# One loop over the 96 pairs of six layers, and another order of the same work, in an adaLN attention kernel with a six-layer local-attention FFN stack

## The chip, the cores and the metric

The kernel runs on one core of a Trainium2 chip. The metric is the device time in microseconds (us). The kernel before takes 3627.0 us, the median of three runs (3613.74, 3627.0 and 3627.95).

## What is computed

The input is 16 sequences of 256 tokens with 128 channels, in float32. A conditioning vector per sequence gives shifts, scales and gates. The first half is one causal attention block with a layer norm; it takes a small part of the time. The second half is a stack of six layers, each a local attention with 16 heads of 64 channels and a gated FFN:

```
for i in range(DEPTH):                       # 6 layers
    x = attn_layer(shift_tokens(x), Wqkv[i], q_scale[i], k_scale[i], Wo[i]) + x
    x = ffn_layer(shift_tokens(x), ln_g[i], ln_b[i], W1[i], b1[i], W2[i], b2[i]) + x
```

attn_layer multiplies by Wqkv (128 x 3072), normalises q and k per head, scales and rotates them, and lets each window of 32 tokens attend to itself and the window before; then come the softmax, the product with v and the projection by Wo (1024 x 128). ffn_layer is a layer norm, a product with W1 (128 x 682), a * gelu(gate), and a product with W2 (341 x 128). shift_tokens moves the second half of the channels by one token. The result is x + gb * (stack's output).

## The kernel before

A sequence of 256 tokens is a *pair*: two tiles (s = 0 and 1) of 128 tokens. The stack works on pairs in a software pipeline. Pair number q counts through all layers, q = L * 16 + f, so there are 96. In frame q each engine does the attention's first steps for pair q, the softmax and outputs for pair q-1, and the projection's rest and the FFN for pair q-2 (and q-3).

The steps by name, with their engine and line, are these. TensorE: x_turn (1025) transposes a tile of x; chunk c (1029 for the four q and k chunks, 1032 for the two v chunks) makes 512 columns of x @ Wqkv in PSUM bank c % 2; turn c (1040) transposes a rotated chunk; sims (1052 and 1059: 8 mask matmuls and 128 small ones) makes the scores; p_turn (1067) transposes the probabilities; outputs (1080, 128 small matmuls) multiplies by v; project (1087) multiplies by Wo; ffn_x_turn (1093), ffn_centred (1099), ffn_gates and ffn_values (1103, 1106), ffn_h_turn (1111) and ffn_down (1117) are the FFN. ScalarE: square (560), t_copy (568), the logarithm and exponential of first_guess (573, 575), v_copy (582), exps (586), pt_copy (591), o_copy (596), y_copy (602 to 604), and the FFN's copies, squares and gelu (608 to 626). VectorE: products (803) multiplies a chunk by the layer's rotary table, which frees the PSUM bank for chunk c + 2; norms, guard, newton (810 to 826); maxima, shifted, sums, inverses (830 to 849); update, ffn_gate, ffn_value, ffn_out (856 to 876). GpSimd: rotary_sum (421), rotate (429), normalise (435), ffn_gated (453), load_x (407), new_tables (412, two instructions a layer), and small FFN steps. SP issues DMAs: bands (316) copies v into windows (8 DMAs for tile 0, 10 for tile 1), and load_qk, load_v, load_wo, load_w1, load_w2 fetch the next layer's weights, each into the one buffer there is, once the last reader in the layer before is done.

Within an engine the order is written out by hand, in the function frame of each engine. Between engines, counting semaphores are waited for; a wait's value is a function of q. The function stream calls frame. Per layer it writes out frames 0, 1 and 2, runs frames 3 to 14 in a Fori loop of 12 passes, and writes out frame 15; three frames of tail follow the last layer. In the written-out frames every wait's value is a constant. In the loop q is a register, and the values are worked out by register instructions on each engine's queue (as at line 1154). Line 223 is the loop.

The tables of two layers fit into the buffer tables. Layer 0's are made ahead of the stack, and those of layer L + 1 in frame 2 of layer L.

Of the kernel before, what the change touches and what calls it, by code (L numbers as in the profile page):

```python
# [12 lines left out]
P = 128  # L13
# [15 lines left out]
KQ = 4  # L29
AHEAD = 3  # L30
# [8 lines left out]
CR = 4  # L39

# [4 lines left out]
def build(nc, a_x, a_wq, a_wk, a_wv, a_wo, f_wqkv, f_qs, f_ks, f_wo, f_g, f_b, f_w1, f_b1, f_w2, f_b2,  # L45
          c_in, wmod, ident_in, masks_in, center_in, rope_in, out):
    with ExitStack() as ctx:
# [57 lines left out]
        tables = sb("tables", [P, 2, 4, TPB, DH])  # L105
# [111 lines left out]
        def stream(eng, frame):  # L217


            def layer_frames(L):  # L220
                for f in range(AHEAD):
                    frame(L * B + f, f, L)
                with eng.Fori(0, B - 1 - AHEAD) as j:
                    frame(L * B + j + AHEAD, j + AHEAD, L)
                frame(L * B + (B - 1), B - 1, L)

            for L in range(DEPTH):
                layer_frames(L)
            for f in range(AHEAD):
                frame(DEPTH * B + f, f, DEPTH)  # L230

        def has(back, f, L):

            if not isinstance(L, int) or not isinstance(f, int):
                return True
            return f >= back if L == 0 else (L < DEPTH or back > f)

        def edge(f, L, at):

            return isinstance(f, int) and f == at and not (isinstance(L, int) and L == DEPTH)  # L240

        def tile_at(f, back, s):

            return (f - back) % B * TPB + s if isinstance(f, int) else (f - back) * TPB + s
# [4 lines left out]
        def _(sp):  # L249
# [71 lines left out]
            def layer_loads(L):  # L321
                q = L * B
                if L == 0:
# [3 lines left out]
                    for f in range(AHEAD):  # L327
                        bands(q + f, 0)
                        bands(q + f, 1)
                else:  # L330
# [4 lines left out]
                    bands(q + 1, 0)  # L335
                    sp.wait_ge(f_hab, q * 2 + CR)
# [6 lines left out]
                with sp.Fori(AHEAD, B - 1) as j:  # L343
                    bands(q + j, 0)
                    bands(q + j, 1)
# [30 lines left out]
        def _(pool):  # L376
# [24 lines left out]
            def load_x(q, s, f, back, L):  # L401

                pool.wait_ge(xT_done, q * 2 + (s + CR))
                if not (isinstance(L, int) and L == 0) or (isinstance(f, int) and f - back == B):
                    pool.wait_ge(f_fin, q * 2 + (s + 1 - NT + CR))
                pool.sem_inc(xs_begun, 1)
                nc.gpsimd.tensor_copy(xs[:], x[:, at_tile(tile_at(f, back, s)), :].rearrange("p a d -> p (a d)")).then_inc(xs_ready, 1)

            def new_tables(L):
                for i, scale in ((2, qsb), (0, ksb)):  # L410
                    row = scale[:, L:L + 1, :].to_broadcast([P, 2 * TPB, DH])
                    nc.gpsimd.tensor_tensor(tables[:, L % 2, i:i + 2].rearrange("p a t d -> p (a t) d"),
# [24 lines left out]
            def ffn_rstd(q):  # L437
                pool.wait_ge(f_ss, q + (1 + CR))
                nc.gpsimd.tensor_tensor(vaf[:], ssf[:], eps[:, 0:TPB], ALU.add).then_inc(f_var, 1)
                pool.wait_ge(f_var, q + (1 + CR))  # L440
                pool.wait_ge(f_hab, q * 2 + CR)
                nc.gpsimd.tensor_tensor(rsf[:], vaf[:], neg_half[:, 0:TPB], ALU.pow).then_inc(f_rstd, 1)

            def ffn_residual(q, L):
                pool.wait_ge(x_upd, q * 2 + (2 + CR))
                pool.wait_ge(f_fin, q * 2 + CR)
                nc.gpsimd.tensor_tensor(xb[:], xf[:], b2all[:, L:L + 1, :].to_broadcast([P, TPB, D]), ALU.add).then_inc(f_xb, 1)
# [7 lines left out]
            def frame(q, f, L):  # L455
                new, one, two = has(0, f, L), has(1, f, L), has(2, f, L)
                if one:
                    rotate(q - 1, 1, 0)
# [5 lines left out]
                if new:  # L464
                    rotary_sum(q, 0, 1)
                    load_x(q, 1, f, 0, L)
                    rotary_sum(q, 0, 2)
                    rotary_sum(q, 0, 3)
                    load_x(q + 1, 0, f, -1, L)
                    rotate(q, 0, 0)  # L470
                if two:
                    ffn_rstd(q - 2)
                if new:
                    rotate(q, 0, 1)
                if one:
                    normalise(q - 1, 1)
                if two:
                    ffn_residual(q - 2, L - 1 if isinstance(f, int) and f < 2 else L)
                if new:
                    rotary_sum(q, 1, 0)  # L480
                    rotary_sum(q, 1, 1)
# [842 lines left out]
```

## Time and profile before

| | |
|---|---|
| median of three runs | 3627.0 us |
| time of the profiled execution | 3617.7 us |
| its span, first to last instruction | 3615.9 us |
| TensorE matmuls busy | 3365.9 us (93%) |
| VectorE / ScalarE / GpSimd busy | 2702.8 / 2418.2 / 2469.9 us (75%, 67%, 68%) |
| instructions in the profile | 157969 |

Busy time is the union of an engine's instructions. A busy TensorE is not one at its peak, since matmuls overlap and their ends are modelled. Setup and the first attention block take the first 274 us of the span; the stack follows.

### The profile page before, as it was taken

To read this page: it belongs to the slowest core of one execution; us is meant where nothing else is said; L and a number is where in the kernel's file an instruction comes from. 1 tells how busy PE (TensorE), PEld (TensorE's weight loads), DVE (VectorE), ACT (ScalarE), POOL (GpSimd) and SP (SyncE) were. 2 spreads that over 40 slices of the span, in tenths; PEclk is the share of its full clock that TensorE was granted. 3 is DMA by queue.
4 is the path that set the end of the run, shared out by engine and by line. 5 is a ranking of instruction groups with operands and counts; after the bars stand their busy time and mean duration, and the time that the engine had idled before them with its cause. 6 is when DMAs were issued, how large, how long until landed. Compare 5 with 4: busy or idle time off the path is not lost.

```text
span 3615.9 us, 157969 instructions
## 1 busy us (share of the span) xinstructions
PE 3365.9 (93%) x64546; PEld 2409.6 (67%) x64546; DVE 2702.8 (75%) x3954; ACT 2418.2 (67%) x4545; POOL 2469.9 (68%) x2110
## 2 busy tenths in 40 slices
PE   5558999999999999999999999999999999999996
PEld 3335676766767776677776677776677776677775
DVE  5657777777777777777777777777777777777774
ACT  2336777766677776677776777776677766677774
POOL 1217777777777777777777777777777777677773
PEclk8779999999999999999999999999999999999998
DMA  3002222222222232222222222223222223222221
GB/s 98 12 16 65 57 55 61 58 74 72 57 63 56 55 83 73 57 54 62 58 68 77 59 62 55 59 68 83 56 55 64 55 55 87 60 60 59 55 62 50
DMA packets 148245, 220.22 MB, mean 61 GB/s; under 512 B 31013, under 2 KB 48563, under 8 KB 148025
## 3 DMA queue, kind: packets, MB, share of 16 engines
q1 hardware_dynamic: 148026, 217.08, 22.4%
q8 instruction: 164, 2.69, 0.3%
q14 instruction: 55, 0.45, 0.0%
HBM read 24.01 MB, written 4.21 MB: 8 GB/s over the span
## 4 chain that ended last, share of the span: by engine, by line
PE 84%; DVE 7%; issue 4%; ACT 3%; POOL 1%; DVEq 0%; SPq 0%; DMA 0%; ACTq 0%; POOLq 0%
PE gp L1029 16%; PE po L1080 11%; PE zp L1087 10%; PE gp L1032 9%; PE simp L1059 7%; PE tp L1040 7%; PE po L1067 5%; DVE prod L803 5%; PE gp L1103 4%; PE gp L1106 3%; PE zp L1117 3%; PE tp L1111 2%; PE simp L1052 2%; PE zp L1099 2%; ACT sq L560 2%
## 5 line engine op out<-in xcount | busy, mean ns | idle before, releaser
L421 POOL TENSOR_TENSOR rsum<-prod 128x512 f32<-128x512 f32 x768 | 975.7, 1275 | 393.7 <-DVE prod L803 382.8
L803 DVE TENSOR_TENSOR prod<-gp,tables 128x1024 f32<-128x1024 f32 x768 | 930.7, 1219 | 73.5 <-ACT sq L560 50.4
L429 POOL TENSOR_TENSOR rsum<-rsum,rn 128x1024 f32<-128x1024 f32 x384 | 726.2, 1902 | 291.8 <-DVE rn L826 291.8
L1029 PE MATMUL gp<-wqkv,yT 128*128 128x512 f32 x1536 | 808.8, 609 | 23.0 <-issue 7.4
L560 ACT ACTIVATE sq<-gp 128x512 f32<-128x512 f32 x768 | 460.1, 599 | 135.8 <-PE gp L1029 134.1
L1040 PEld LDWEIGHTS tp<-ident,rsum 128*128 128x128 f32 x3072 | 361.7, 142 | 268.9 <-issue 132.7
L435 POOL TENSOR_TENSOR pr<-pr,pinv 128x1024 f32<-128x1024 f32 x192 | 365.3, 1903 | 186.6 <-DVE pinv L849 179.0
L1040 PE MATMUL tp<-ident,rsum 128*128 128x128 f32 x3072 | 472.8, 277 | 6.2 <-POOL rsum L429 3.7
L1080 PEld LDWEIGHTS po<-pT,vw 64*64 64x64 f32 x24576 | 382.2, 135 | 123.0 <-issue 111.4
L810 DVE TENSOR_REDUCE n<-sq 128x16 f32<-128x1024 f32 x384 | 464.1, 1209 | 0.0
L1080 PE MATMUL po<-pT,vw 64*64 64x32 f32 x24576 | 407.1, 220 | 34.0 <-issue 33.8
L568 ACT ACTIVATE qT<-tp 128x512 f32<-128x512 f32 x384 | 233.2, 607 | 248.5 <-PE tp L1040 248.4
L1087 PEld LDWEIGHTS zp<-wo,oT 128*128 128x128 f32 x3072 | 365.6, 192 | 26.4 <-DVE x L876 1.1
L1087 PE MATMUL zp<-wo,oT 128*128 128x128 f32 x3072 | 381.6, 277 | 0.7 <-DVE x L876 0.7
L1032 PE MATMUL gp<-wqkv,yT 128*128 128x512 f32 x768 | 377.3, 600 | 2.5 <-DVE prod L803 1.2
L568 ACT ACTIVATE kT<-tp 128x512 f32<-128x512 f32 x384 | 228.3, 595 | 150.1 <-PE tp L1040 147.5
L1059 PE MATMUL simp<-kT,qT 64*32 64x64 f32 x24576 | 284.9, 225 | 20.8 <-issue 20.7
L1059 PEld LDWEIGHTS simp<-kT,qT 64*32 64x32 f32 x24576 | 279.0, 105 | 33.9 <-issue 23.6
L586 ACT ACTIVATE pr<-pr 128x1024 f32<-128x1024 f32 x192 | 203.1, 1058 | 119.1 <-DVE pr L836 119.1
L864 DVE SCALAR_TENSOR_TENSOR hg<-gp,rsf,bias 128x341 f32<-128x341 f32 x192 | 110.1, 573 | 223.6 <-PE gp L1103 219.8
L1029 PEld LDWEIGHTS gp<-wqkv,yT 128*128 128x128 f32 x1536 | 233.1, 191 | 50.8 <-issue 26.1
L830 DVE TENSOR_REDUCE nmax<-simp 128x16 f32<-128x1024 f32 x192 | 234.4, 1221 | 14.3 <-PE simp L1059 11.1
(242 smaller groups left out, 5087.1 us busy)
## 6 DMA issues: line engine op xcount, KB each, us to landing
vw<-v SPq DMA_DIRECT2D x1152, 128.0 KB, 2.3
vw<-v SPq DMA_DIRECT2D x576, 64.0 KB, 2.0
wqkv<-in_L_ffn_Wqkv SPq DMA_DIRECT2D x24, 256.0 KB, 3.1
wqkv<-in_L_ffn_Wqkv SPq DMA_DIRECT2D x6, 512.0 KB, 3.7
wo<-in_L_ffn_Wo SPq DMA_DIRECT2D x24, 128.0 KB, 3.0
x<-in_L_attn_x SPq DMA_DIRECT2D x4, 512.0 KB, 8.0
out<-x SPq DMA_DIRECT2D x4, 512.0 KB, 4.4
x<-in_L_ffn_W SPq DMA_DIRECT2D x1, 2046.0 KB
```

What stands on the lines that cost most here:

```text
L421: nc.gpsimd.tensor_tensor(rsum[:, c].rearrange("p (h x d) -> p h x d", x=2, d=DH // 2), straight, crossed[:, :, ::-1, :], ALU.add).then_in ...
L429: nc.gpsimd.tensor_tensor(both, both, rn[:, 2 * i * HPC:(2 * i + 2) * HPC, None].to_broadcast([P, 2 * HPC, DH]), ALU.mult).then_inc(rot_do ...
L560: nc.scalar.activation(sq[:, c], G[c % 2], ACT.Square).then_inc(sq_done, 1)
L568: nc.scalar.activation(dst, T.rearrange("p (c t) -> p c t", c=4), ACT.Copy).then_inc(t_copied, 1)
L803: nc.vector.tensor_tensor(prod[:, c % 2].rearrange("p (w h d) -> p w h d", w=2, d=DH), G[c % 2][:, None, :].to_broadcast([P, 2, CH]).rearr ...
L810: nc.vector.tensor_reduce(n2[:, 2 * i * HPC:(2 * i + 2) * HPC], sq[:, 2 * i:2 * i + 2].rearrange("p c (h d) -> p (c h) d", d=DH), AX.X, AL ...
L1029: last = mm(G[c % 2], yT[:, s, 0:P], wqkv[:, CHUNK_COL[c]:CHUNK_COL[c] + CH], start=True, stop=True)
L1032: last = mm(G[c % 2].rearrange("p (c d) -> p c d", d=DH), yT[:, s, 0:P], heads, start=True, stop=True)
L1040: last = nc.tensor.transpose(T[:, i * P:(i + 1) * P], rsum[:, c, i * P:(i + 1) * P], ident[:])
L1059: last = mm(SIM[ab][w * WIN:(w + 1) * WIN, c * BAND:(c + 1) * BAND], qT[head, c, w * WIN:(w + 1) * WIN], kT[head, c, keys:keys + BAND], st ...
L1080: last = mm(PO[ab][to:to + DH, col], vw[rows, s, w, pair * DH:(pair + 1) * DH], pT[rows, pair, w * WIN:(w + 1) * WIN], start=True, stop=Tr ...
L1087: last = mm(Z[:, 0:D], oT[:, c, :], wo[:, c, :], start=(c == 0), stop=(c == PAIRS - 1))
```

## The change

1. Stream. Frames -1, 0 and 1 are written out, one Fori loop runs over q = 2 to 94 (93 passes, across the layers), and frames 95, 96 and 97 are written out. Each pair's work now ends in frame q + 2.

```
-AHEAD = 3
+AHEAD = 2
+LOADED = 3
+WO_LOADS = 64
+FR = CR + NT
-            def layer_frames(L):
-                for f in range(AHEAD):
-                    frame(L * B + f, f, L)
-                with eng.Fori(0, B - 1 - AHEAD) as j:
-                    frame(L * B + j + AHEAD, j + AHEAD, L)
-                frame(L * B + (B - 1), B - 1, L)
-
-            for L in range(DEPTH):
-                layer_frames(L)
-            for f in range(AHEAD):
-                frame(DEPTH * B + f, f, DEPTH)
+            for q in range(-1, AHEAD):
+                frame(q)
+            with eng.Fori(AHEAD, DEPTH * B - 1) as q:
+                frame(q)
+            for q in range(DEPTH * B - 1, DEPTH * B + AHEAD):
+                frame(q)
+        def layer_of(p):
+            return p // B if isinstance(p, int) else (p >> 4).with_bounds(min_val=0, max_val=DEPTH - 1)
+        def tile_at(p, s):
+            return p % B * TPB + s if isinstance(p, int) else (p & (B - 1)) * TPB + s
```

2. What depended on the frame's place in the layer now depends on a register. Waits for weights stand in every frame, the rotary tables of all layers are kept, and f_fin (the output of the FFN) starts higher so that load_x can wait for it in every frame.

```
-        tables = sb("tables", [P, 2, 4, TPB, DH])
+        tables = sb("tables", [P, DEPTH, 4, TPB, DH])
...
-            new_tables(0)
+            for L in range(DEPTH):
+                new_tables(L)
             pool.wait_ge(x_full, B)
-            pool.sem_inc(xs_begun, 1)
-            nc.gpsimd.tensor_copy(xs[:], x[:, 0, :]).then_inc(xs_ready, 1)
             stream(pool, frame)
...
-                                        tables[:, L % 2, at:at + 2, s, None, :].to_broadcast([P, 2, HPC, DH]),
+                                        tables[:, at_tile(L), at:at + 2, s, :].rearrange("p l w d -> p (l w) d")[:, :, None, :].to_broadcast([P, 2, HPC, DH]),
...
+                    pe.wait_ge(wq_in[3], layer_of(q) * 16 + 16)
                     chunk(q, 0, 3)
```

SP keeps its loop per layer (LOADED instead of AHEAD) and waits once more, for f_hgb, before it loads W1.

3. Order. These are the orders of one steady frame, on TensorE. Two numbers behind a name are tile and part; `'` is pair q-1, `''` pair q-2, `'''` pair q-3, `+` pair q+1.

```
before: chunk 0,0 | h_turn''' 1 | down''' 0 | chunk 0,1 | turn' 1,0 | down''' 1 | chunk 0,2 | turn' 1,1 | project'' 1 |
  turn' 1,2 | chunk 0,3 | ffn_x_turn'' | turn' 1,3 | p_turn' 0 | chunk 0,4 | x_turn 1 | chunk 0,5 | sims' 1 | centred'' |
  outputs' 0 | gates'' 0 | values'' 0 | turn 0,0 | chunk 1,0 | turn 0,1 | chunk 1,1 | turn 0,2 | gates'' 1 | p_turn' 1 |
  turn 0,3 | chunk 1,2 | values'' 1 | project' 0 | chunk 1,3 | x_turn+ 0 | sims 0 | h_turn'' 0 | chunk 1,4 | chunk 1,5 | outputs' 1
after:  turn' 1,1 | chunk 0,3 | project'' 1 | turn' 1,2 | chunk 0,4 | ffn_x_turn'' | turn' 1,3 | p_turn' 0 | centred'' |
  chunk 0,5 | sims' 1 | x_turn 1 | gates'' 0 | values'' 0 | turn 0,0 | x_turn+ 0 | chunk 1,0 | turn 0,1 | chunk 1,1 |
  outputs' 0 | gates'' 1 | turn 0,2 | values'' 1 | chunk 1,2 | turn 0,3 | chunk 1,3 | project' 0 | chunk 1,4 | p_turn' 1 |
  chunk 1,5 | sims 0 | h_turn'' 0 | chunk+ 0,0 | h_turn'' 1 | chunk+ 0,1 | down'' 0 | outputs' 1 | turn 1,0 | chunk+ 0,2 | down'' 1
```

After, on the others. The two halves of first_guess are now separate calls (log, exp), and the exponential also waits for rn_done.

```
ScalarE: square 0,0 | exps' 0 | square 0,1 | t_copy' 1,0 | o_copy'' 1 | square 0,2 | square 0,3 | t_copy' 1,1 | t_copy' 1,2 |
  ffn_y_copy'' | log, exp 0 | t_copy' 1,3 | ffn_squares'' | v_copy 0 | pt_copy' 0 | y_copy 1 | t_copy 0,0 | square 1,0 |
  t_copy 0,1 | square 1,1 | exps' 1 | y_copy+ 0 | t_copy 0,2 | o_copy' 0 | square 1,2 | t_copy 0,3 | square 1,3 | gelu'' |
  v_copy 1 | log, exp 1 | h_copy'' 0 | pt_copy' 1 | h_copy'' 1
VectorE: norms 0,0 | products 0,2 | update'' 1 | norms 0,1, guard 0 | products 0,3 | newton 0 | ffn_gate'' 0 | ffn_value'' 0 |
  maxima' 1, shifted' 1 | products 1,0 | products 1,1 | ffn_gate'' 1 | ffn_value'' 1 | sums' 1, inverses' 1 | products 1,2 |
  products 1,3 | norms 1,0 | norms 1,1 | update' 0 | guard 1 | maxima 0 | newton 1 | shifted 0 | ffn_out'' 0 | products+ 0,0 |
  sums 0 | products+ 0,1 | inverses 0 | ffn_out'' 1
GpSimd: rotary_sum' 1,3 | rotate' 1,0 | rotate' 1,1 | rotary_sum 0,0 | normalise' 0 | rotary_sum 0,1 | residual'' | rotate 0,0 |
  rstd'' | load_x+ 0 | rotary_sum 0,2 | rotary_sum 0,3 | load_x+ 1 | rotate 0,1 | rotary_sum 1,0 | rotary_sum 1,1 |
  normalise' 1 | rotary_sum 1,2 | gated'' 0 | gated'' 1
```

The waits that guard shared buffers (t_copied for the transposes' PSUM bank, sub_done for the scores', o_copied for the outputs') move from the step functions into TensorE's frame, and some are waited for twice.

## Rows read from the trace of the kernel before

**Rows 1.** The page's first part: busy time, share of the span, instructions.
```profile
PE 3365.9 (93%) x64546; PEld 2409.6 (67%) x64546; DVE 2702.8 (75%) x3954; ACT 2418.2 (67%) x4545; POOL 2469.9 (68%) x2110
```

**Rows 2.** Windows: stretch, length, busy us (instructions) of PE, PEld, DVE, ACT, POOL, clock, DMA.
```profile
274.05:368.24 94.19, 82.98 (x1588) 56.17 (x1592) 70.00 (x90) 59.09 (x109) 68.41 (x54) 0.98 0.25 65
368.24:3499.44 3131.20, 3043.53 (x60628) 2185.90 (x60617) 2408.09 (x3276) 2208.56 (x4004) 2295.62 (x1919) 1.00 0.24 63
3499.44:3615.90 116.46, 87.68 (x1750) 66.00 (x1736) 64.52 (x91) 59.86 (x103) 53.41 (x47) 0.89 0.20 53
```

**Rows 3.** Windows of ten loop pairs in each layer: sum and mean of the six.
```profile
sum 2024.28, PE 1996.43 PEld 1434.34 DVE 1592.44 ACT 1455.33 POOL 1509.48; mean PE 332.74 PEld 239.06 DVE 265.41 ACT 242.56 POOL 251.58
```

**Rows 4.** Windows of single pairs of layer 2: two at the border, the loop's exit.
```profile
1398.38:1432.73 34.35, 33.10 (x688) 24.19 (x678) 26.09 (x36) 24.31 (x45) 25.21 (x21) 1.00 0.31 87
...
1468.32:1507.20 38.88, 35.49 (x688) 24.56 (x678) 26.51 (x36) 24.25 (x44) 25.16 (x21) 0.96 0.20 53
...
1844.00:1877.12 33.12, 32.92 (x689) 23.89 (x678) 26.29 (x36) 24.31 (x45) 25.16 (x21) 1.00 0.23 60
```

**Rows 5.** TensorE's waits (total us, times, longest): 1507 to 1844, then 1362 to 1507.
```profile
PE gp L1103 <- DVE prod L803: 2.0, 10, 0.2
PE gp L1029 <- issue: 1.8, 10, 0.2
...
PE po L1080 <- issue: 4.3, 4, 1.3
```

**Rows 6.** DMA queues (packets, MB, share): 1320 to 1510, then 1510 to 1844.
```profile
q8 instruction: 27, 0.44, 1.0%
...
q1 hardware_dynamic: 12480, 19.67, 22.3%
```

**Rows 7.** The chain of waits (start, us, what), inside one loop pair.
```profile
1643.29 2.00 PE po L1080 x128
1645.29 0.77 PE gp L1103 x2
1646.06 0.57 PE gp L1106 x2
1646.64 0.44 PE tp L1040 x4
...
1648.05 0.60 ACT sq L560
...
1648.77 1.24 DVE prod L803
...
1655.52 0.86 PE gp L1029 x2
...
1656.49 0.34 PE simp L1052 x8
1656.83 1.28 PE simp L1059 x85
...
1662.31 0.18 issue
1662.48 1.12 PE gp L1029 x2
```

**Rows 8.** The timeline of ScalarE in that loop pair: the value copy.
```profile
1641.93 1.02 ACT L582 ACTIVATE v<-gp 128x1024 f32<-128x1024 f32 x1
```

**Rows 9.** Line 1154's instructions: count, shortest/median/longest ns, first and last start.
```profile
L1154 PEldq FUSED_REGOPS  x72: 37/42/42, 358.0 to 3488.9; - x72
L1154 PEldq EVENT_SEMAPHORE  x6: 51/51/51, 267.0 to 3003.3; - x6
```

**Rows 10.** Line 412's instructions, the rotary tables.
```profile
L412 POOL TENSOR_TENSOR tables<-rope,ksb x6: 722/727/899, 260.6 to 2552.1; 128x256 f32<-128x256 f32 x6
```

**Rows 11.** Line 316's issues, and the page's line on their landing.
```profile
L316 SPq DMA_DIRECT2D vw<-v x108: 469/595/612, 1544.5 to 1835.2; - x108
...
vw<-v SPq DMA_DIRECT2D x1152, 128.0 KB, 2.3
```

More of the change, by code:

```diff
@@ L453, in ffn_gated, with frame @@
                 nc.gpsimd.tensor_tensor(hm[:, s], ha[:, s], gg[:, s], ALU.mult).then_inc(f_hm, 1)
[L455 to L456 removed]
+            def frame(q):
+                ahead, new, one, two = (has(q + 1), has(q), has(q - 1), has(q - 2))
                 if one:
+                    rotary_sum(q - 1, 1, 3)
                     rotate(q - 1, 1, 0)
@@ L626, in ffn_h_copy, with frame @@
                 nc.scalar.activation(hT[:, s, :], T[:, 0:3 * P], ACT.Copy).then_inc(f_hTc, 1)
-            def frame(q, f, L):
-                new, one, two, three = (has(k, f, L) for k in range(4))
+            def frame(q):
+                ahead, new, one, two = (has(q + 1), has(q), has(q - 1), has(q - 2))
                 if new:
                     square(q, 0, 0)
-                if three:
-                    ffn_h_copy(q - 3, 1)
                 if one:
@@ L663, in frame @@
                     t_copy(q, 0, 1)
+                    square(q, 1, 1)
+                if one:
+                    exps(q - 1, 1)
+                if ahead:
+                    y_copy(q + 1, 0)
+                if new:
+                    t_copy(q, 0, 2)
                 if one:
                     o_copy(q - 1, 0)
-                if new:
-                    square(q, 1, 1)
-                    t_copy(q, 0, 2)
-                if two:
-                    ffn_gelu(q - 2)
                 if new:
@@ new lines, in frame @@
+            def frame(q):
+                ahead, new, one, two = (has(q + 1), has(q), has(q - 1), has(q - 2))
+                if one:
+                    pe.wait_ge(t_copied, (q - 1) * (2 * KQ) + (5 + CR))
+                    turn(q - 1, 1, 1)
+                if new:
+                    pe.wait_ge(prod_done, q * (2 * KQ) + (2 + CR))
+                    pe.wait_ge(wq_in[3], layer_of(q) * 16 + 16)
+                    chunk(q, 0, 3)
+                if two:
+                    if has(q - 3):
+                        pe.wait_ge(f_fin, (q - 3) * 2 + (2 + FR))
+                    else:
+                        pe.wait_ge(x_upd, (q - 2) * 2 + (1 + CR))
```

436 lines of the change are left out of this document (238 added, 198 removed).

## The prediction

> **What bounds the kernel now.** I read the page first: TensorE is busy 93% of the span and no other engine is above 75% [rows 1]. So the chain of waits can hardly leave TensorE, and I asked next how long one pair of tiles takes. The marks are the starts of the value copies (ScalarE, line 582) of each pair; the windows cut there give 94.19 us of fill (three pairs, the third the first pass through a loop), 91 pairs in 3131.20 us (34.41 each) and 116.46 us from there to the end [rows 2]. Before the first mark lie 274.05 us of setup. The granted clock is 1.00 in the long window, the upper of its two levels, so it is no term of the sum.
>
> The 34.41 is a mean of two unlike kinds. In each layer ten pairs lie between marks inside the Fori loop: 2024.28 us for 60 pairs, 33.74 each [rows 3]. The others lie in frames that are written out (four per layer), or in the first pass through a loop: 34.35 to 38.88 us in layer 2, whereas the pair in which the loop is left takes 33.12 [rows 4]. From 3131.20 I take 2024.28 and five pairs of 33.12; 941.3 us are left for 26 pairs, 36.2 each. They do the same arithmetic as a loop pair.
>
> The waits tell why. Ten loop pairs have TensorE idle for 2.0 us on VectorE's products and 1.8 us on "issue" (nothing that the profile shows); four border pairs have 4.3 us of "issue" before the output matmuls, in four pieces [rows 5], and about as much before the similarity matmuls. These are the two places where 256 short instructions stand in a row. The DMA view shows what runs only there: 27 transfers on the instruction queue q8 (0.44 MB, so 16 KB each) in the 190 us at one border, none in the 334 us of loop that follow, where the copies' queue is the only one [rows 6]. I read this as TensorE's code being fetched while it is first passed, too slowly for the dense stretches, and staying on chip while a loop repeats. 27 transfers for about five frames are 5.4 blocks of 16 KB for each.
>
> **The change part by part.**
>
> *One loop for all layers.* Frames q = 2 to 94 become one body. Of the 91 pairs, the 26 of 36.2 us become loop pairs. If the order were as now, the 91 would take 91 x 33.74 = 3070.3, 60.9 us less. The fill of 94.19 (its third pair, 35.80, is the first pass, fetched in both kernels) and the 116.46 behind the loop I leave as they are.
>
> *The new order inside a frame.* TensorE's matmuls are the same. How low can a pair go? At the exit of the loop, 33.12 us with 32.92 busy [rows 4]; in the loop 33.27 busy [rows 3] and about 0.4 idle. The floor is thus about 32.9. A loop pair loses 0.18 at the branch, which comes just behind the outputs, and 0.26 on the chunk that follows it (1.12 against 0.86); at ffn_gates(1) it waits for the square and the products of the chunk before, 1.96 us from 1648.05 to 1650.01, with only two transposes and a chunk beside them [rows 7]. In the new order outputs(q-1,0) (2.00 us) stands inside that chain, so its wait goes; the branch comes behind ffn_down (0.67) and a chunk, where TensorE has work queued.
>
> What is late next? I laid the new order out by hand with the durations of that chain and of ScalarE's copies [rows 7, 8]. Two places are tight. (a) From chunk(q,0,5) to turn(q,0,1) ScalarE has v_copy 1.02, pt_copy 1.02, y_copy 0.20 + 0.27 + 0.27 and t_copy 0.60; y_copy waits for nothing new, t_copy for turn(q,0,0). TensorE has sims 1.62, x_turn 0.11, gates 0.77, values 0.57, turn 0.44, x_turn 0.11, chunk 0.86 = 4.5 us; t_copy is through at 4.2. Slack 0.3. (b) From ffn_values(0) to ffn_values(1) VectorE has gate and value (0.57 each, the first begun earlier), maxima, shifted and two products, done some 5.6 us on; TensorE has 5.9 us (turn, x_turn, chunk, turn, chunk, outputs, gates, turn). Slack 0.3 again. The others came out at 0.4 to 3 us. So I expect no stall that repeats, but none of these slacks excludes one; bounds 0 and 1 us a pair, taken 0.
>
> *More waits, from registers.* By my count of the code TensorE's frame has 79 waits where it had 63, five kinds of them on a layer number worked out from q. One register operation takes 0.042 us on TensorE's queue, a wait of its own 0.051 [rows 9]. 16 x 0.093 = 1.5 us a pair is the upper bound, were nothing queued ahead; 0 is the lower. A wait ahead of a 0.86 us chunk is covered by it, as those of today are (no idle time but the branch's). I take 0.1. Cover is thin only behind outputs and sims. VectorE's products now find their table through a register too, two or three times 0.04 us each, beside an engine that is busy 265.4 of 337.4 us in ten pairs [rows 3]: nothing, or part of (b).
>
> *Pair time.* 32.9 + 0.2 (the branch, kept at what it costs today, though it may be covered) + 0.1 = 33.2. 91 x 33.2 = 3021.2, against 3131.2: **-110.0 us**.
>
> *Tables.* GpSimd now makes the rotary tables of all six layers before it copies the first x tile. It is in order, and TensorE's first transpose waits for that copy: it starts right behind the second of two tables. Ten more at 0.73 us [rows 10] put 7.3 us on the path: **+7.3**. The later layers' tables were off the path, so nothing comes back.
>
> *Loads.* SP's loop is unchanged but for one more wait. bands(q,1) starts when outputs(q-1,1) is done; ten DMAs of 0.595 us to issue and 2.3 to land [rows 11] are 8.3 us, and v_copy(q+1,0) waits for them. Behind that outputs TensorE now has 10.4 us until v_copy could start, 12.8 before. Slack 2.1: nothing. Layer weights: the next wqkv is asked for behind bands(q,0), by my layout some 5 us ahead of its first chunk; nothing, or a few us in each of five layers.
>
> *Tail.* The last pair's chain (attention, projection, FFN, the final scaling) fills the last 83 us, and it stays. One frame fewer holds it, but each step waits for the one before: 0, give or take 4.
>
> Sum: -110.0 + 7.3 = -102.7. The profiled execution took 3617.7 us, so 3515.0. The runs' median is 3627.0, from which the same sum gives 3524.3. I forecast between them, **3520**.
>
> [...] The loop rows show no fetch in the ten passes and branches of that window [rows 6]. [...]
>
> **The rivals.**
> A, the forecast: pairs of 32.9 to 33.5 us, 3488 to 3543.
> B, only the borders go and the new order has as many small waits as the old one: 33.74 a pair, -60.9 + 7.3, 3564 by the profiled run. For it: slacks of 0.3 us with register work on every engine. Against it: the two named losses of rows 7 are taken away.
> C, **slower by a late engine**: ScalarE at place (a) is late each frame. It decides when v_copy to t_copy slip by more than the slack 0.3 plus the 1.13 us between 33.2 and the break-even, (3131.2 - 7.3) / 91 = 34.33. Were one more 1.02 us copy and its handovers in that path, 34.9 a pair: 91 x 34.9 - 3131.2 + 7.3 = +52, 3670. Against it: ScalarE is busy 242.6 of 337.4 us only [rows 3].
> D, **slower by fetching**: the longer body doesn't stay on chip, and each pair costs what a border pair does, 36.2: +163.0 + 7.3, 3788. Against it: 5.4 blocks already stay, and the additions are some 30 to about 1,340 matmuls and weight loads a frame [rows 1].
> E, the border loss has another cause (layer loads, bursts on the DMA queues) and stays at 26 pairs: only 0.54 x 91 = 49 less, 3576. Against it: the fill's and loops' first passes, without weight loads, lose the same.
>
> **Chances.** A 0.62, B 0.20, C 0.06, D 0.05, E 0.05, and 0.02 for pairs under 32.9. 0.5% (18 us) is about what a measurement of this kernel can tell from no change: faster than 3609 holds A, B, E and a little of the rest, 0.88; within it 0.04; slower 0.08. A range from 3478 (pairs of 32.8) to 3597 (pairs of 34.0, from the median) leaves out C, D and little more.
>
> **What would show it.** Right: q8 transfers only at start, first pass and end, a fifth of the 164 of before; marks of line 582 equally spaced at 33.2 us from q = 3 to 94, without steps every 16; TensorE busy about 95%; "issue" before outputs and sims gone but for a few; the first xs copy near 268.7 us. Wrong: q8 transfers in every pass (D); an idle time of turn(q,0,1) on ScalarE or of ffn_values(1) on VectorE that repeats over 90 times (B, C); longer pairs around every sixteenth (E); v_copy waiting for a DMA.

## The result, and the profile after

The changed kernel takes **3465.9 us** (median of four runs, 3465.2 to 3467.4), against 3627.5 for the kernel before on the same chip (four runs): a ratio of 0.9564, with a 95% interval of 0.9543 to 0.9585. It is 162 us faster, where 107 were forecast (3520), and lies 12 us below the range given (3478 to 3597). Its profiled execution took 3466.2 us, with a span of 3464.4. One kernel among the experiments (e4) took 3459.5.

The busy line of the page after [rows 1]:

```profile
PE 3295.8 (95%) x64545; PEld 2420.1 (70%) x64545; DVE 2657.1 (77%) x3954; ACT 2427.6 (70%) x4543; POOL 2461.7 (71%) x2109
```

The same three stretches after, cut at the value copies of pairs 0, 3 and 94, now line 580 [rows 2]:

```profile
283.68:374.28 90.60, 83.76 (x1516) 55.80 (x1523) 68.34 (x90) 58.91 (x111) 66.27 (x54) 0.96 0.26 67
374.28:3345.49 2971.21, 2971.21 (x60624) 2194.03 (x60616) 2364.83 (x3276) 2218.17 (x4005) 2282.82 (x1912) 1.00 0.25 65
3345.49:3464.40 118.91, 89.56 (x1809) 69.56 (x1793) 63.33 (x88) 60.46 (x101) 54.65 (x48) 0.86 0.20 52
```

In the long window TensorE is busy for its whole length, to the hundredth of a microsecond. The 91 pairs take 32.65 us each, at borders between layers as elsewhere. The difference of 151.6 us between the two profiled executions is made up like this: +9.6 ahead of the first mark, -3.6 in the fill, -160.0 in the 91 pairs, +2.4 behind them. Pairs of 33.2 were forecast; 0.55 x 91 = 50 us is nearly the whole miss.

The DMA queues of the page after, the answer to the first line of [rows 6]:

```profile
q8 instruction: 26, 0.43, 0.1%
```

That is 26 transfers in the whole execution, where the kernel before had 164. The two costliest waits of any engine between 400 and 3300 us after (us in total, times, longest) [rows 5]. None is TensorE's own:

```profile
POOL rsum L424 <- DVE rn L834: 380.0, 178, 2.5
ACT qT L564 <- PE tp L1046: 365.0, 355, 1.2
```

The other engines wait for TensorE or for each other; no idle time of TensorE shows in this stretch.

The clearest lines are those at ffn_gates(1), where the old order loses time [rows 7]. TensorE's timeline before (start, us, operation, and in brackets the idle time ahead of it):

```profile
1647.84 0.66 PE L1040 MATMUL tp<-ident,rsum 128*128 128x128 f32 x4
1648.33 1.02 PE L1029 MATMUL gp<-wqkv,yT 128*128 128x512 f32 x2
1649.19 0.66 PE L1040 MATMUL tp<-ident,rsum 128*128 128x128 f32 x4
1650.05 0.84 PE L1103 MATMUL gp<-w1c,yTf 128*128 128x341 f32 x2 [0.20 <-DVE prod L803]
```

And after:

```profile
1652.47 1.02 PE L1036 MATMUL gp<-wqkv,yT 128*128 128x512 f32 x2
1653.43 2.07 PE L1084 MATMUL po<-pT,vw 64*64 64x32 f32 x128
1655.43 0.84 PE L1107 MATMUL gp<-w1c,yTf 128*128 128x341 f32 x2
1656.11 0.60 PE L1046 MATMUL tp<-ident,rsum 128*128 128x128 f32 x4
1656.54 0.74 PE L1110 MATMUL gp<-w1c,yTf 128*128 128x341 f32 x2
```

Outputs (L1084, 2.07 us) now fill the time in which VectorE makes two products (2.34 us from 1653.89). The lines also show how a wait hides in busy time. From the start of a turn to the start of what follows it are 0.43 us when nothing is late (1656.11 to 1656.54), and 0.86 at 1649.19 before. So 0.43 us were lost there, of which the bracket shows 0.20. The rest stands as "busy": the turn's own row, 0.66 us from 1647.84, ends 0.17 us after the chunk behind it has begun, and such ends are modelled. So the full busy time after doesn't by itself exclude short waits.

### The profile page after: what moved, and what is told of

It is laid out like the page before. It is cut to its first block and busy times, and to the rows that moved or that the text cites. A ratio compares the mean times of both kernels' runs of the same rounds, so it can differ in the third digit from the quotient of the medians.

```text
span 3464.4 us, 162598 instructions
## 1 busy us (share of the span) xinstructions
PE 3295.8 (95%) x64545; PEld 2420.1 (70%) x64545; DVE 2657.1 (77%) x3954; ACT 2427.6 (70%) x4543; POOL 2461.7 (71%) x2109
## 5 line engine op out<-in xcount | busy, mean ns | idle before, releaser
L811 DVE TENSOR_TENSOR prod<-gp,tables 128x1024 f32<-128x1024 f32 x768 | 920.0, 1218 | 33.2 <-ACT sq L556 21.8
L1036 PE MATMUL gp<-wqkv,yT 128*128 128x512 f32 x1536 | 799.5, 603 | 2.1 <-DVE prod L811 1.4
L1046 PEld LDWEIGHTS tp<-ident,rsum 128*128 128x128 f32 x3072 | 369.0, 142 | 162.9 <-ACT qT L564 64.7
L1091 PEld LDWEIGHTS zp<-wo,oT 128*128 128x128 f32 x3072 | 375.4, 193 | 92.9 <-issue 92.3
L1084 PEld LDWEIGHTS po<-pT,vw 64*64 64x64 f32 x24576 | 376.7, 135 | 88.9 <-issue 77.4
L1039 PE MATMUL gp<-wqkv,yT 128*128 128x512 f32 x768 | 401.0, 604 | 3.3 <-DVE prod L811 3.3
L1084 PE MATMUL po<-pT,vw 64*64 64x32 f32 x24576 | 398.3, 220 | 3.9 <-issue 3.9
L1064 PEld LDWEIGHTS simp<-kT,qT 64*32 64x32 f32 x24576 | 277.6, 105 | 11.2 <-issue 1.0
L1036 PEld LDWEIGHTS gp<-wqkv,yT 128*128 128x128 f32 x1536 | 239.6, 191 | 36.4 <-DVE hg L872 18.6
L844 DVE TENSOR_TENSOR pr<-simp,nmax 128x1024 f32<-128x1024 f32 x192 | 235.1, 1224 | 11.5
L580 ACT ACTIVATE v<-gp 128x1024 f32<-128x1024 f32 x192 | 196.7, 1024 | 60.5 <-PE gp L1039 47.1
```

What stands on the lines that cost most here:

```text
L811: nc.vector.tensor_tensor(prod[:, c % 2].rearrange("p (w h d) -> p w h d", w=2, d=DH), G[c % 2][:, None, :].to_broadcast([P, 2, CH]).rearr ...
L1036: last = mm(G[c % 2], yT[:, s, 0:P], wqkv[:, CHUNK_COL[c]:CHUNK_COL[c] + CH], start=True, stop=True)
L1039: last = mm(G[c % 2].rearrange("p (c d) -> p c d", d=DH), yT[:, s, 0:P], heads, start=True, stop=True)
L1046: last = nc.tensor.transpose(T[:, i * P:(i + 1) * P], rsum[:, c, i * P:(i + 1) * P], ident[:])
L1064: last = mm(SIM[ab][w * WIN:(w + 1) * WIN, c * BAND:(c + 1) * BAND], qT[head, c, w * WIN:(w + 1) * WIN], kT[head, c, keys:keys + BAND], st ...
L1084: last = mm(PO[ab][to:to + DH, col], vw[rows, s, w, pair * DH:(pair + 1) * DH], pT[rows, pair, w * WIN:(w + 1) * WIN], start=True, stop=Tr ...
```

## The experiments

The marks are the starts of the value copies, as above; "pairs" are the intervals inside the loop. Beside e1 to e4 the kernel before took 3615.0 us in the median, where it had taken 3627.5 beside the change; the pair time of 32.65 is the same in the traces of after, e1 and e4, so the arguments go by pair times. e3, e5 to e11, e14 and e16 are single runs. The first theory: (1) TensorE's code is fetched only when it is first passed, (2) the order's gain is cover for one wait and for the branch, (3) the added waits and the slacks cost next to nothing. The rival throughout is that the loop and the order can't be told apart, or that one of them does nothing.

**e1, the new order with the borders written out again.**

```
-            for q in range(-1, AHEAD): frame(q)
-            with eng.Fori(AHEAD, DEPTH * B - 1) as q: frame(q)
+            frame(-1)
+            for L in range(DEPTH):
+                for f in range(3): frame(L * B + f)
+                with eng.Fori(L * B + 3, L * B + B - 1) as q: frame(q)
+                frame(L * B + B - 1)
```

> The changed kernel's order, with frames written out at the layer borders as before (0, 1, 2 and 15 of each layer, 12 passes in each loop). Theory (the borders cost because TensorE's code is fetched there): the inner pairs stay at 32.65 us, the 26 border pairs cost some 2.5 us more each, as 36.2 against 33.74 did before: about 3466 + 65 = 3531 us, and some 150 transfers on q8. Rival (the borders cost because of the weight loads, which the new order bears better): 3466 us, all pairs near 32.65.

Measured: 3494.0 us, ratio 0.9662 (0.9643 to 0.9681). Pairs in the loops 32.65; the others 32.2 to 36.9. From the page of e1, and TensorE's waits from 1360 to 1500:

```profile
q8 instruction: 165, 2.70, 0.3%
```

```profile
PE simp L1067 <- issue: 2.1, 1, 2.1
PE zp L1035 <- issue: 2.0, 1, 2.0
PE po L1087 <- issue: 1.0, 2, 0.5
```

The transfers and the "issue" are back wherever frames are written out, while after, with the same weight loads, has no longer pair. So the border loss comes with the written-out code (of the 165 transfers 134 lie between 400 and 3379 us; of the 26 of after none between 432 and 3379). But under the new order borders cost 28 us, not the 65 expected. Five borders are worth 33.5 us in the 95 intervals between marks (their mean is 32.92 against 32.57), and the time ahead of them and behind takes 6 back. A part of a border's price is the clock, by windows cut at the marks: six of the 26 border pairs of before had a granted clock of 0.95 or 0.96 (a mean: the clock records of this trace, as of every other here, hold 1.00 and 0.50 and nothing between) and took 37.9 us in the mean, the other 20 at 1.00 took 35.7. In e1 two had 0.95, at 36.9 and 36.4 us; the other 24 took 33.7. [Rows 4] show one of the six, 38.88 us at 0.96, in which TensorE had stood idle for 2.1 us on "issue" ahead of the last similarity matmuls (to 1487.62); the windows 1489:1490 and 1490:1491 have 0.50.

**e2, the old order in one loop.** stream, the layer waits, the tables and f_fin as in the change; the four frames in the order of before.

> The old order, in one loop over all layers, with the weight waits in every frame and the tables of all layers made ahead. Theory (loop and order act apart): pairs of 33.74 us as in the old inner loops, so 3617.7 - 60.9 + 9.6 (tables) = 3566 us. Rival 1 (the loop alone gives the 32.65): about 3466 us. Rival 2 (register waits are dear where the order has little slack): pairs of 34.1 or more, over 3600 us.

Measured: 3606.7 us, ratio 0.9976 (0.9965 to 0.9987). The borders are gone (31 transfers on q8), but the pairs take 34.10 where the old loops had 33.74 [rows 3]. TensorE's waits in ten of them:

```profile
PE gp L1093 <- DVE prod L794: 3.1, 10, 0.3
PE gp L1019 <- DVE prod L794: 3.0, 10, 0.3
PE gp L1019 <- issue: 2.7, 10, 0.3
```

0.61 us a pair on the products and 0.27 on "issue", where [rows 5] has 0.2 and 0.18 on their lines. The starts of TensorE's blocks tell where the 0.35 is lost. At gates(1) the wait is 0.11 longer, but the two blocks behind it give that back. 0.28 stand ahead of chunk(q,0,2), in each pair compared, and 0.09 at the branch. That chunk waits for VectorE's products(q,0,0), which follow ffn_out and the point where VectorE's own loop closes. The chunk and those products, first in before, then in e2:

```profile
1666.60 1.12 PE L1029 MATMUL gp<-wqkv,yT 128*128 128x512 f32 x2
1668.89 1.13 PE L1019 MATMUL gp<-wqkv,yT 128*128 128x512 f32 x2 [0.30 <-DVE prod L794]
```

```profile
1665.31 1.23 DVE L803 TENSOR_TENSOR prod<-gp,tables 128x1024 f32<-128x1024 f32 x1 [0.21 <-issue]
1667.61 1.23 DVE L794 TENSOR_TENSOR prod<-gp,tables 128x1024 f32<-128x1024 f32 x1 [0.48 <-issue]
```

The total met the second rival (over 3600 us). Of the 61 us expected from the loop only 8 came: in the profiled executions the 26 written-out pairs gave 51 back, and 27 on the other 65 pairs, 10 us ahead of the first mark and 4 behind the last took 41 away. So the gain isn't a loop that brings most and an order that adds to it. By e1 and e2 the loop is worth 8 us with the old order and 28 with the new; the order 121 with the borders and 141 with the one loop (by medians; the two ways add up to 149, not 162, since they start from the 3615.0 of before).

**e3, a body of two frames.** One pass of the loop does frames 2j + 2 and 2j + 3; the order is that of the change.

> The changed kernel with two frames in each pass of the loop (46 passes), so that the body is some 11 blocks of 16 KB instead of 5.5. Theory (a body stays on chip only while it fits): each pass is fetched anew, some 500 transfers on q8, and pairs cost 2.5 to 3.5 us more: 3466 + 93 x 2.5 to 3.5 = 3700 to 3790 us. Rival (a loop of any length stays, or the fetch is hidden): 3466 us within 5.

Measured: 3863.7 us, pairs of 34.2 to 41.4, 37.1 in the mean. The page, and TensorE's waits from 1360 to 1728:

```profile
q8 instruction: 622, 10.19, 1.2%
```

```profile
PE simp L1065 <- issue: 13.7, 10, 2.2
PE tp L1047 <- issue: 11.2, 4, 3.4
```

The same ten pairs as a window; the third number from the end is the granted clock:

```profile
1360.00:1728.00 368.00, 341.59 (x6656) 250.27 (x6654) 258.67 (x359) 243.97 (x440) 250.72 (x210) 0.96 0.24 63
```

Less the 26 of after, that is some 13 transfers in each of 46 passes. The edit changes nothing else, so a body that isn't fetched again (one transfer in the 92 passes of after from 366 us on) and one whose every pass brings 13 are 4.4 us a pair apart, where 2.5 to 3.5 were expected. A block is 16 KB here too (10.19 MB in 622). That the one body stays on chip and the other doesn't is how I read these counts; between some 5.4 blocks and some 11 no length was run. TensorE is idle for 2.6 us of a pair, and its granted clock is 0.96 where after has 1.00. By my estimate 0.04 of 36.8 us, some 1.5 us a pair, is the clock; what the fetches cost without it isn't shown. My rival D was a real danger, one frame away.

**e4, the tables of later layers made later.** GpSimd makes those of layers 1 to 3 behind frame -1 and those of 4 and 5 behind frame 0; VectorE waits for all ahead of its loop.

```
-            for L in range(DEPTH):
-                new_tables(L)
+            new_tables(0)
...
+                for L in {-1: (1, 2, 3), 0: (4, 5)}.get(q, ()): new_tables(L)
```

> The changed kernel with layer 0's tables alone made ahead of the first x copy; those of layers 1 to 3 follow frame -1 on GpSimd, those of 4 and 5 frame 0. Theory (the ten extra table instructions are on the start path and nowhere else): the first value copy comes 7 to 9 us earlier, and the end with it: 3466 - 8 = 3458 us. Rival (GpSimd, now late for the fill's rotary sums, gives it back): 3463 to 3466 us.

Measured: 3459.5 us (3454.8 to 3460.6, four runs), ratio 0.9563 (0.9548 to 0.9579). The first mark comes at 277.45 instead of 283.68, 6.2 us earlier where 7 to 9 were expected; the third pair of the fill takes 34.4 instead of 33.2. By the medians this kernel is 6.4 us below the change, but the two ratios to the kernel before are the same (0.9563 and 0.9564), so only the earlier mark is shown.

**e5, outputs(q-1,0) out of the chain.** In the change, on TensorE alone:

```
+                if one: outputs(q - 1, 0)      # ahead of chunk(q, 1, 0)
                 chunk(q, 1, 0) | turn(q, 0, 1) | chunk(q, 1, 1)
-                if one: outputs(q - 1, 0)
                 ffn_gates(1)
```

> The changed kernel with outputs(q-1,0) moved from behind chunk(q,1,1) to ahead of chunk(q,1,0), nothing else. Theory (the block of 2 us inside the chain of chunk, square and products is what took the old order's wait at gates(1) away): from the end of chunk(q,1,0) to gates(1) there are then 1.4 us of work and 2.05 us of chain, and values(1) follows the second products; 0.65 to 0.9 us more a pair, 3466 + 60 to 84 = 3526 to 3550 us, with an idle time before gates or values in every pair. Rival (TensorE's small hidden waits elsewhere take it up): under 0.2 us a pair, below 3485 us.

Measured: 3589.6 us, pairs of 33.90: +1.25, more than the 0.65 to 0.9 expected. TensorE's only wait in ten pairs:

```profile
PE gp L1107 <- DVE prod L811: 9.3, 10, 0.9
```

**e6, the branch behind the outputs.** TensorE's last three steps of the frame (turn 1,0, chunk+ 0,2, down'' 1) become the first of the next, so the loop closes behind outputs(q-1,1). The order of instructions stays.

> The changed kernel with TensorE's loop closed right behind outputs(q-1,1), where the old order had it; turn 1,0, chunk 0,2 and down 1 open the next pass, and their order stays. Theory of the prediction (the branch costs 0.18 and the chunk behind it 0.26 when the queue is empty behind the dense block): up to 0.44 us a pair, 3484 to 3507 us. Rival (the branch is covered there too, and the old 0.4 had another cause): 3466 us within 5.

Measured: 3488.1 us, pairs of 32.90: +0.25, of which the trace shows 0.18 as idle:

```profile
PE tp L1046 <- issue: 1.8, 10, 0.2
```

**e7, sixty more waits.** Three more waits on loaded weights, their values worked out from q, ahead of each chunk and turn on TensorE.

> The changed kernel with 60 more waits a frame on TensorE's queue, three ahead of each chunk and turn, all on semaphores long reached, with register values. Theory (TensorE's queue runs ahead of the array, so such instructions are covered): pairs stay at 32.65, 3466 us within 5. By the prediction's rate of 0.1 us for 16 waits: +0.4 a pair, 3501 us. Upper bound, nothing covered: 60 x 0.093 = 5.6 us a pair, 3985 us.

Measured: 3484.0 us, pairs of 32.88: +0.23, or 0.004 us a wait (in the trace 32 of the 60 are instructions of their own), with no idle time of TensorE between 400 and 3300 us but 0.5 us in two waits for a load of wqkv. The trace does show the queue ahead of the matmuls, as by 0.43 us at ffn_down, whose weight loads start at 1711.75 and whose matmuls at 1712.18. The theory (3466) and the prediction's rate (3501) both missed, one on each side; the upper bound (3985) is far off. At this rate the 16 waits of the change are worth under 0.1 us.

**e8, ScalarE late at place (a).** Two more copies of 0.6 us ahead of t_copy(q,0,0).

> The changed kernel with two more copies of 512 columns (0.6 us each) on ScalarE ahead of t_copy(q,0,0), the place (a) that the prediction called tight with a slack of 0.3 us. Theory (the slack is as laid out): 1.2 - 0.3 = 0.9 us more a pair, 3466 + 84 = 3550 us, the idle time before turn(q,0,1). Rival 1 (the slack is larger than laid out): less, 3466 us if it is over 1.2. Rival 2 (a cause elsewhere on ScalarE is late too): over 1.2 a pair, above 3578 us.

Measured: 3495.7 us, pairs of 32.92: +0.27. That is rival 1. ScalarE's busy time grew by 112.4 us, 1.17 a pair, so 0.9 of it found room.

**e9, the tables at a fixed address.** e2 with the products of every layer reading tables[:, 0:1].

> Old order in one loop as in e2, but VectorE's products all read the table of layer 0, at an address without a register (so the later layers compute with the wrong table; nothing else is left out). e2's pairs are 34.09 us where the old inner loops had 33.74. Theory: the 0.35 comes from the table's address, which VectorE's queue works out ahead of each of the eight products in the chain that TensorE waits for: pairs of 33.75 to 33.85, TensorE's idle time on VectorE's products back from 0.61 to 0.35 us a pair, total about 3580. Rival: it comes from the layer waits on TensorE's queue or the changed shape of the loads: pairs stay at 34.05 to 34.10, total about 3606.

Measured: 3604.2 us, pairs of 34.04, 0.05 less than e2. The idle time did go down, at gates(1) from 0.31 to 0.20 us and ahead of chunk(q,0,2) from 0.30 to 0.13 (VectorE's gap before those products from 0.48 to 0.31), but TensorE's blocks are then later elsewhere, 0.11 us of it ahead of x_turn(q+1,0). So the table's address is most of the added wait for the products, and yet only 0.05 of the pair. The rest is what the rival names, and no run splits it further.

**e10 to e12, the two moves in the old order.** From e2: e10 moves outputs(q-1,0) behind chunk(q,1,1) and o_copy one step on; e11 moves TensorE's outputs(q-1,1) to the start of the next frame, so that the branch comes behind chunk(q,1,5); e12 does both.

> Old order in one loop as in e2, with one move on TensorE: outputs(q-1,0) from ahead of gates(0) to behind chunk(q,1,1), and the copy behind it on ScalarE one step later. Theory: the order's gain is mainly cover for the chain from chunk(q,1,0) to gates(q-2,1). Low end: the 0.61 us of idle time that the trace of e2 shows goes: pairs of 33.45 to 33.5. High end: the mirror of e5, 1.25 less: 32.85. I expect 33.3, total about 3535. Rival: another wait is right behind and takes its place (the transposes waiting for ScalarE's copies): pairs of 33.8 to 34.1.

> Old order in one loop as in e2, but TensorE's loop closes behind chunk(q,1,5) instead of behind outputs(q-1,1); the order of the instructions is the same. Theory: the branch costs 0.24 (from e6) to 0.44 us behind a dense block and nothing behind two large chunks: pairs of 33.65 to 33.85, idle time on 'issue' from 0.26 to under 0.05 us, total about 3577. Rival: TensorE waits for VectorE's products later in the frame anyway and the time comes back there: pairs of 34.0 to 34.1.

> Old order in one loop with both moves, outputs(q-1,0) in the chain and the branch behind chunk(q,1,5). If the two moves are independent and are all of the order's gain, pairs come to the 32.65 us of the change: total about 3475. By the idle times of e2 alone (0.61 and 0.26) they come to 33.2, total about 3525. By e5 and e6 (1.25 and 0.24) they come to 32.60. I expect 33.0, so that some 0.35 is left for the rest of the order (transposes moved away from each other, centred ahead of the chunk).

Measured: e11 3565.7 us, pairs of 33.66 (-0.43, as expected: 0.27 of "issue" and what stood behind it; the 0.28 ahead of chunk(q,0,2) stays). e10 3832.7 us, pairs of **36.54**, and e12 3788.6 (ratio 1.0483, 1.0435 to 1.0532), pairs of 36.08, where 33.3 and 33.0 were expected. The move that is worth 1.25 us in the new order costs 2.4 in the old one. TensorE's waits in e10, in a little under ten pairs:

```profile
PE po L1057 <- ACT oT L586: 10.1, 9, 1.1
PE gp L1019 <- DVE hg L855: 9.0, 9, 1.0
PE gp L1019 <- DVE prod L794: 3.0, 10, 0.3
PE tp L1030 <- POOL rsum L420: 3.0, 9, 0.3
```

The 2 us of outputs had stood where they covered three other things: the gate on VectorE that frees chunk(q,1,0)'s bank, GpSimd's rotation before turn(q,0,0), and, by being early, the copy that p_turn(q-1,1) needs. My low rival for e10 (a wait right behind takes its place) came true, at a price beyond both ends.

**e13 to e16, with the neighbours moved too.** From e12: VectorE's gate(0) and value(0) ahead of maxima and shifted, its sums and inverses behind value(1); ScalarE's exps behind square(q,1,1); p_turn(q-1,1) behind chunk(q,1,3). e14 is e13 with outputs(q-1,0) at its old place. e15 and e16 are e13 and e14 with GpSimd's normalise(q-1,1) behind rotary_sum(q,1,1), and its gated products behind rotary_sum(q,1,2).

> e12 (old order in one loop, outputs(q-1,0) in the chain, branch covered; pairs of 36.08 us) with the neighbours adapted as in the change: VectorE's gate and value of tile 0 ahead of maxima and shifted, its sums and inverses behind value(1); ScalarE's exps one step behind square(q,1,1); TensorE's p_turn(q-1,1) behind chunk(q,1,3). Theory: outputs(q-1,0) covered three waits where it stood, which e12 shows per pair as 1.12 (the copy of the outputs before p_turn), 1.01 (gate before chunk(q,1,0)) and 0.33 us (the rotation before turn(q,0,0)); with the neighbours adapted all three go, and the wait for the products too: pairs of 33.0 to 33.3, total about 3515. Rival: the gain of the order isn't to be had from this part of the frame: pairs stay at 33.6 or more, 3560.

> e13 with outputs(q-1,0) left at its old place ahead of gates(0), everything else as in e13. Theory: the neighbours by themselves give nothing, since the wait for the products at gates(1) is still there: pairs of 33.6 to 33.7 as in e11, total about 3565, and e13 minus this is what outputs in the chain is worth (0.4 to 0.6 us a pair). Rival: the neighbours are the gain: pairs of 33.0 to 33.3 here too.

> e13 (38.5 us a pair) with GpSimd's order adapted too: normalise(q-1,1), which stood ahead of residual and rotary_sum(q,1,0) and waited 8.9 us there for inverses that now come later, goes behind rotary_sum(q,1,1), and the gated products behind rotary_sum(q,1,2), as in the change. Theory: with the step moved on all four engines the waits named in e13 go, and outputs in the chain pays: pairs of 33.0 to 33.3, total about 3515. Rival: some other in-order queue has a new wait, since the rest of each engine's frame is still in the old order: pairs of 33.6 to 36.5.

> e14 (38.3 us a pair, outputs(q-1,0) at its old place) with the same change of GpSimd's order as e15. Theory: pairs of 33.6 to 33.8, the wait for the products at gates(1) remains, total about 3565; e15 minus this is what outputs in the chain is worth, 0.4 to 0.6 us. Rival: these orders of VectorE, ScalarE and GpSimd carry the gain: 33.0 to 33.3.

Measured: e13 4035.9 us (ratio 1.1157), pairs of 38.69; e14 4005.5, pairs of 38.28; e15 3902.1 (ratio 1.0780), pairs of 37.25; e16 3875.6, pairs of 36.90. All four are misses. GpSimd's timeline in e14:

```profile
1702.19 1.90 POOL L426 TENSOR_TENSOR pr<-pr,pinv 128x1024 f32<-128x1024 f32 x1 [8.91 <-DVE pinv L841]
```

VectorE's inverses had moved, GpSimd's normalise had not, and everything behind it in GpSimd's order stood for 8.9 us. With that moved too (e15), ScalarE's and VectorE's other steps are still in the old order, and TensorE waits elsewhere, in e15 for instance 1.49 us before p_turn:

```profile
1701.64 1.09 PE L1058 MATMUL po<-ident,pr 128*128 128x128 f32 x8 [1.49 <-POOL pr L426]
```

These four don't say what outputs in the chain is worth in a good order. They say that a part of the new order doesn't work without the rest.

**e17, both moves undone in the new order.** The edits of e5 and e6 together.

> The changed kernel with the edits of e5 and e6 together: outputs(q-1,0) ahead of chunk(q,1,0), and TensorE's branch right behind outputs(q-1,1). Alone they cost 1.25 and 0.24 us a pair. Theory: the two are independent and together are the difference between the new order and the old one in one loop (34.09): pairs of 32.65 + 1.49 = 34.14, total about 3611. Rival 1: they overlap, since TensorE waits at gates(1) for VectorE anyway and what the branch loses is won back there: pairs of 33.9, total 3589. Rival 2: they add up to more.

Measured: 3608.6 us (3606.2 to 3609.6, eight runs), ratio 0.9977 (0.9966 to 0.9988), pairs of 34.14. The sum of e5 and e6 was 34.14 (1.25 + 0.24 on 32.65); e2, the old order in one loop, has 34.10 and took 3606.7 us. In the new order the two moves are independent of each other, and without them it is no better than the old one. TensorE's pair in e17 waits again at the products (9.3 us in ten pairs) and at the branch (1.9). That the sum meets e2's pair is in part chance: e17 has 0.93 us of idle time at gates(1) and none ahead of chunk(q,0,2), e2 has 0.31 and 0.30.

## Why the prediction was right or wrong

**What bounds the kernel, and the borders.** TensorE set the end, and does. The reading of q8 holds as far as the counts go: transfers and "issue" appear where frames are written out (164 transfers before, 165 in e1), nearly vanish with one body (26 after, 31 in e2), and are in every pass of the body of two frames (622, and 13.7 and 11.2 us of "issue" in ten pairs, e3). That it is TensorE's code, and that the "issue" is a wait for it, stays my reading: the view of the queues names no engine, and "issue" is idle time for which the profile shows no cause. The 256 short instructions are, for one tile, 128 weight loads and 128 matmuls: 0.106 and 0.216 us each for the similarity (L1059), 0.135 and 0.219 for the outputs (L1080), medians from 1600 to 1640 us before. That the clock is no term of the sum, as I had it, was too quick: the mean of the long window rounds to 1.00, but six of the 26 border pairs had 0.95 or 0.96, with stretches at 0.50.

**One loop for all layers: -60.9 if the order stays.** Wrong by itself. e2 shows 8 us. The pairs of 36.2 did go; but I let them become 33.74, the pair of the old inner loops, and they and all others became 34.10. The loss stands ahead of chunk(q,0,2), which waits for VectorE's first products behind its own branch (0.28), and at TensorE's branch (0.09). What of e2 makes it (layer waits, register values in more instructions) stays open; taking the table's address away gives 0.05 back (e9). I had asked what the added work costs only for the new order.

**The new order.** The two places that I read in [rows 7] were the right ones: with both moves undone the gain is gone (e17). That isn't to say that the old order lost all of it there. From start to start of TensorE's blocks, a pair of before (at 1642 us) and one of after (at 1582 us) differ by 0.43 ahead of gates(1) and 0.25 at the branch, and by 0.12 at centred and 0.10 each at project, at down, and at gates with p_turn; the x_turns cost 0.06 more after. The size of the two I had too small. I took idle times, and the idle time shows part of a wait: at gates(1) the bracket shows 0.20 where 0.43 were lost (the lines above), and e5's wait shows 0.93 idle for 1.25 a pair.

**Pair time: 32.9 + 0.2 + 0.1 = 33.2. This is the step that failed, in all three of its terms.**
- *The floor of 32.9* was mis-sized. I took the busy time of the exit pair [rows 4] and called it the least that a pair can take. A loop pair had 33.27 busy before [rows 3], and has 32.65 after with the same matmuls. So 0.62 us had stood in the rows as work that the same matmuls don't need, and 0.27 or more in my exit pair. With the branch at 0 and the waits at 0.06, this term came to 32.6, 0.3 less than I took. Neither row of busy time was a floor. The weight loads' own time stayed where the matmuls' busy time fell: 2185.90 and 2194.03 us in the long window, 70% of 3131.20 and 74% of 2971.21, against 3043.53 and 2971.21.
- *The branch, 0.2*: 0 in the trace of after, where no idle time of TensorE shows. It now stands behind a large chunk and ffn_down. In a pass after, TensorE's queue has the branch at 1605.6 to 1605.8, 1.5 us ahead of the turn that opens the next pass (1607.29), with the chunk (from 1605.77) and ffn_down (from 1606.63) under way or to come; before, it has it at 1662.0 to 1662.2, 0.3 ahead of the chunk at 1662.48, behind the outputs. e6 shows what it costs elsewhere, 0.25, and e11 0.43 in the old order. I had written that it might be covered and kept the cost all the same.
- *The waits, 0.1*: under 0.1, by e7 some 0.06.

**The slacks.** (a) and (b) held, and no stall repeats. For t_copy itself the 0.3 of (a) is right: after, it ends 0.32 us ahead of turn(q,0,1). But it isn't the room for a late ScalarE, as rival C took it, since the engine stands idle ahead of that copy until TensorE's turn(q,0,0) is done:

```profile
1585.82 0.60 ACT L564 ACTIVATE qT<-tp 128x512 f32<-128x512 f32 x1 [0.71 <-PE tp L1046]
```

0.71 + 0.32 is 1.0 us; e8 found 0.9. (b) wasn't tested by itself. C and B did not come, nor did E (e1). D did not come; e3 shows its transfers, 13 in every pass, and a price of its own, 4.4 us a pair.

**Tables +7.3.** The first mark came 9.6 us later. From the first table to the first x copy are 1.6 us before and 8.4 after: the ten tables took 6.8, so the term was right within 0.5. 1.4 us more lie ahead of the tables, in code that the change leaves alone (the first table starts between 259.8 and 263.4 us in the six kernels compared), and 1.4 between the first x copy and the mark, 12.6 before and in e2, 14.0 with the new order. That last part is a cost of the order that I had put at nothing.

**Loads 0.** This term was right: no pair at a layer's start is longer, and the value copies wait for TensorE's chunks (35.2 us in 89 waits from 400 to 3300), not for a transfer. **Tail, 0 give or take 4:** right, +2.4; the fill gained 3.6, which I had left as it was.

**The longer body.** In the trace of after, the first pass through the one body (332 to 366 us) brings 5 transfers on q8, and the 92 behind it (to 3368) one in all, ahead of 432 us. A body of two frames brings some 13 in each pass (e3). So what is shown is one body of some 5.4 blocks, by my estimate from the 27 transfers of [rows 6], that isn't fetched again, and one of some 11 that is.

**The range.** It ended at 3478 because I gave pairs under 32.9 only 0.02. Two of the three terms were costs that I had written down as possibly nothing, and the third was read from one pair. All three could err only to one side, and the range should have gone there. With the two losses of [rows 7] taken whole, 0.43 at gates(1) by starts and 0.18 + 0.26 at the branch, 33.74 comes down to 32.87, and the same sum to 3485 from the profiled execution, 3490 by the way in which the 3520 was formed. The last 0.2 can't be seen in those rows; it is mainly the shorter centred, project and down named above.

## What to carry to other kernels

When a busy engine's instructions overlap, take the time from the start of one block to the start of the next, at its best occurrence, as the price of that block. Busy time was no floor here (33.27 us a pair before, 32.65 after with the same matmuls), and the idle time in front of an instruction was only a part of what its wait cost (0.20 of 0.43 us at gates(1), 0.93 of 1.25 in e5). For a pair of before the sum of these prices gives some 31.9 us (an estimate from the block starts of one pair), and after takes 32.65: it bounded the gain and didn't forecast it. Before a long dense block is moved, list what it covers where it stands, on every engine: the same move was worth 1.25 us a pair in one order and cost 2.4 in another. And look for fetches in the passes of a body that grows (one in 92 passes with one frame here, 13 a pass and 4.4 us a pair with two), and put the branch behind work that is already queued (no idle time behind a chunk and ffn_down, 0.25 us a pair behind the outputs).

## What the runs showed of the hardware that was not expected

- A loop body of some 5.4 blocks of 16 KB is passed 93 times with 5 transfers on q8 in the first pass and one in all the others; one of twice that length brings some 13 in each pass and costs 4.4 us a pair, with the granted clock down from 1.00 to 0.96 (e3).
- Written-out frames cost less in one order than in the other, with as many transfers (165 and 164): the 26 border pairs took 1.3 us more than their neighbours in the new order (e1) and 2.5 in the old one. Outputs no longer follow directly on sims and chunks there; that this is the reason was not tried. Nor was it tried why the clock fell in six pairs of the old order and in two of the new.
- Sixty more waits worked out from registers cost TensorE 0.23 us a pair, 0.004 each (e7). The old order lost 0.35 us a pair with the loop's added work (e2), most of it where TensorE waits for VectorE's first products behind VectorE's branch, but no run shows that the waits are the cause.
